# A mixture-of-experts stage: accumulating writes one by one, the shared expert's halves added in PSUM, and all low parts of weights on VectorE

## The reference, cut to the stage that changes

Five sublayers come before. The last one is a mixture of 32 experts with 8 chosen per token and a shared expert that always runs; `x` has 2 x 1024 tokens of 256 values.

## Time and profile before

| what | value |
|---|---|
| median of 3 runs | 2422.12 us (2420.09 to 2426.78) |
| the profiled execution's own time / its span | 2424.71 us / 2422.9 us |
| busy: PE, DVE, ACT, POOL | 2141.2, 1525.6, 1263.5, 1141.4 us |
| granted TensorE clock, mean of the span | 0.932 |
| PE idle before the up products (L3069), most for POOL's low parts (L3315) | 63.1 us, 61.7 of it |
| chain that ended last: POOL writes L3325, POOL low parts L3315 | 4%, 2% of the span |

### The profile page before, as it was taken

How to read it: one execution, slowest core, us unless ns; L and a number is a source line. 1 busy time by engine, 2 the same in 40 slices (tenths; PEclk the granted TensorE clock), 3 DMA queues, 4 the chain that set the end, 5 groups by cost and what they waited for, 6 DMA issues and landing times.

```text
span 2422.9 us, 66229 instructions
## 1 busy us (share of the span) xinstructions
PE 2141.2 (88%) x27363; PEld 1767.8 (73%) x27363; DVE 1525.6 (63%) x3375; ACT 1263.5 (52%) x3488; POOL 1141.4 (47%) x1215
## 2 busy tenths in 40 slices
PE   5899999999889999739996999999967979888896
PEld 4688888888767888638984666666646868777785
DVE  5877667776545665467753766656747756656564
ACT  4655554455226767405552766667542545445453
POOL 2344334442324443316874434201077677766666
PEclk9899999999999999859997999999887989989898
DMA  4010101011012000113534000000033756556654
GB/s 146 25 37 12 37 29 37 11 37 69 3 48 71 19 19 20 47 50 105 123 62 91 2 2 2 17 13 2 2 107 126 237 178 139 140 139 136 149 134 79
DMA packets 115724, 163.88 MB, mean 68 GB/s; under 512 B 31968, under 2 KB 92000, under 8 KB 114016
## 3 DMA queue, kind: packets, MB, share of 16 engines
q1 hardware_dynamic: 89024, 119.27, 15.8%
q0 software_dynamic: 26400, 40.39, 8.9%
HBM read 116.39 MB, written 43.23 MB: 66 GB/s over the span
## 4 chain that ended last, share of the span: by engine, by line
PE 63%; POOL 12%; issue 9%; DVE 9%; ACT 4%; DMA 2%; POOLq 0%; SPq 0%; DVEq 0%; ACTq 0%
PE bank L3069 9%; PE bank L1903 7%; PE bank L802 4%; POOL out L3325 4%; PE bank L1490 4%; PE bank L892 3%; PE bank L902 3%; PE bank L906 3%; POOL f_wp L3315 2%; PE bank L1571 2%; POOL blocks L501 2%; PE bank L2310 2%; DVE a_acc L1005 2%; PE bank L1555 1%; PE bank L1538 1%
## 5 line engine op out<-in xcount | busy, mean ns | idle before, releaser
L3069 PE MATMUL bank<-f_exT,f_wp 128*128 128x512 f32 (+1 forms) x1392 | 318.0, 380 | 63.1 <-POOL f_wp L3315 61.7
L3069 PEld LDWEIGHTS bank<-f_exT,f_wp 128*128 128x128 f32 x1392 | 245.0, 201 | 106.9 <-POOL f_wp L3315 64.9
L3315 POOL TENSOR_TENSOR f_wp<-wa,f_wp 128x768 fp32r<-128x768 f32 x96 | 189.5, 2067 | 104.7 <-ACT f_wp L3251 104.7
L1005 DVE SCALAR_TENSOR_TENSOR a_acc<-a_praw,a_convw,a_acc 128x256 f32<-128x256 f32 x345 | 198.5, 582 | 9.4 <-ACT a_acc L1150 1.2
L3069 PE MATMUL bank<-f_wp,f_Hp 128*128 128x256 f32 x1272 | 179.2, 289 | 10.4 <-DVE X L3228 9.8
L3069 PEld LDWEIGHTS bank<-f_wp,f_Hp 128*128 128x128 f32 x1272 | 167.6, 194 | 16.4 <-DVE X L3228 10.4
L3213 DVE TENSOR_TENSOR bank<-bank,f_G 128x512 f32<-128x512 f32 (+1 forms) x124 | 76.9, 620 | 154.2 <-PE bank L3069 154.1
L3325 POOL DMA_INDIRECT out<-f_Y,f_id x98 | 152.8, 1559 | 40.4 <-issue 35.5
L3274 ACT ACTIVATE f_G<-bank 128x512 f32<-128x512 f32 (+1 forms) x124 | 66.6, 537 | 188.7 <-PE bank L3069 188.4
L1088 DVE COPY_PREDICATED wa<-masks,bank 128x512 f32<-128x512 uint8 x128 | 93.5, 733 | 103.4 <-PE bank L906 103.2
L501 POOL DMA_INDIRECT blocks<-wa,wd x128 | 131.2, 1025 | 41.7 <-issue 39.1
(11 more groups left out here) (463 smaller groups left out, 5988.7 us busy)
## 6 DMA issues: line engine op xcount, KB each, us to landing
wa<-in_f_w SPq DMA_DIRECT2D x118, 384.0 KB, 3.4
wa<-in_c_w SPq DMA_DIRECT2D x64, 256.0 KB, 3.5
f_ex<-blocks SPq DMA_DIRECT2D x20, 584.0 KB, 4.5
wb<-grown SPq DMA_DIRECT2D x4, 1536.0 KB, 7.4
a_KQg<-grown SPq DMA_DIRECT2D x4, 1536.0 KB, 7.7
a_E<-decays SPq DMA_DIRECT2D x16, 256.0 KB, 4.2
f_ex<-blocks SPq DMA_DIRECT2D x9, 292.0 KB, 3.4
X<-in_x SPq DMA_DIRECT2D x4, 512.0 KB, 5.3
```

The costliest lines, as they stand in the source:

```text
L1005: i = v.e.scalar_tensor_tensor(A_, praw[:, c, :, j:j + BT_], convw[:, c, j:j + 1], A_, ALU.mult, ALU.add)
L3069: i = t.e.matmul(out_, lhsT[x], rhs[y], start=n == 0 and k == 0, stop=n == 2 and k == nk - 1, skip_group_check=True)
L3315: g.e.tensor_tensor(wp[:, 1], w, whole(wp[:, 0]), ALU.subtract).then_inc(split_done.sem, 1)
```

```diff
-            weight_of = lambda p: p // 4 if p < NSP else p - NSP + NSH
+            weight_of = lambda p: p % NSH if p < NSP else p - NSP + NSH
...
+            on_dve = lambda k: True
...
-            at_pass = {2: second[0:2], 3: second[2:4], 4: second[4:6], 5: second[6:8], 6: second[8:], 7: [("table",)]}
+            at_pass = {2: [("ln", "F", last)], 3: second[0:2], 4: second[2:5] + [("high", 3)], 5: second[5:8], 6: second[8:]}
+            at_pass.update({NSP + 1 + i: [("table", i)] for i in range(4)})
             late_sends = [("send", n, b) for b in range(NB4) for n in range(NTH, NT)]
-            order = [("split", 0), ("stat", "F", last), ("high", 0)] + sends[SENT_AHEAD:]
-            order += [("high", 1), ("norm", "F", last)]
-            for p in range(NP + LAG + 2):
-                if p == 1:
-                    order += [("ln", "F", last), ("high", 2)]
-                elif p == 2:
-                    order += [("high", 3)]
+            order = [("split", 0), ("high", 0), ("stat", "F", last), ("split", 1)] + sends[SENT_AHEAD:] + [("norm", "F", last)]
+            for p in range(NP + LAG + 6):
                 order += at_pass.get(p, [])
+                if p in (1, 2):
+                    order += [("high", p)]
...
-                t, j = tile_of(p - LAG - 1)
-                if t >= 0 and j == EB - 1:
-                    order += [("scatter", t)] + [s for s in late_sends if s[2] == t + 4]
+                t, j = tile_of(p - LAG - EB)
+                if 0 <= t < NTILE and j < slots[t] // P:
+                    order += [("scatter", t, j)]
+                    if j == 3:
+                        order += [s for s in late_sends if s[2] == t + 4]
...
+                elif what == "down" and s[1] < NSP and s[1] % NSH:
+                    before = ("down", s[1] - 1, s[2])
+                    at[s] = at[before]
+                    at[s].at[k] = at[s].at[("F",) + before]
...
             def split_made(e, k):
-                c = low_dve if k < EARLY else split_done
+                c = low_dve if on_dve(k) else split_done
...
                         t.wait_ge(pair(p)[1].emptied, pair(p)[1].at["F", "up", p])
-                        free(t, *s)
+                        part, parts_ = (p % NSH, NSH) if p < NSP else (0, 1)
+                        if part == 0:
+                            free(t, *s)
                         for m in range(2):
                             cols = slice((2 * half + m) * P, (2 * half + m + 1) * P)
                             i = three(t, b.ap[:, m * D:(m + 1) * D], (h[:, 0, cols], h[:, 1, cols]),
-                                      (wp[:, 0, 2 * D:3 * D], wp[:, 1, 2 * D:3 * D]), 0, 1)
-                        i.then_inc(b.filled, 1)
+                                      (wp[:, 0, 2 * D:3 * D], wp[:, 1, 2 * D:3 * D]),
+                                      part == 0 and (m == 0 or parts_ == 1), part == parts_ - 1)
+                        if part == parts_ - 1:
+                            i.then_inc(b.filled, 1)
...
-                        if k < EARLY:
+                        if on_dve(k):
                             v.wait_ge(high_done.sem, high_done.at[k,])
                             v.e.tensor_tensor(wp[:, 1], w, whole(wp[:, 0]), ALU.subtract).then_inc(low_dve.sem, 1)
...
-                        if t > 3:
-                            v.wait_ge(scattered, 16 * tiles_before[t - 3])
                         e_ = ex[t % 2]
-                        v.step(v.e.tensor_copy(ido[t % 4][:, 0:n], e_[:, 0:n, D + NE1]))
...
+                        if p < NSP and p % NSH < NSH - 1:
+                            continue
                         if p < NSP:
                             filled(v, *s)
-                            if p >= 4:
-                                emptied(v, "down", p - 4, half)
...
+                    elif what == "prep":
+                        t = s[1]
+                        n = slots[t] // P
+                        rows_arrived(c, t)
+                        if t > 3:
+                            c.wait_ge(scattered, 16 * tiles_before[t - 3])
+                        c.e.activation(ido[t % 4][:, 0:n], ex[t % 2][:, 0:n, D + NE1], ACT.Copy).then_inc(ids_ready.sem, 1)
...
                     elif what == "scatter":
-                        t = s[1]
-                        n = slots[t] // P
-                        downs_emptied(g, NSP + EB * t + EB - 1)
-                        g.wait_ge(prepared.sem, prepared.at[t,])
+                        _, t, m = s
+                        emptied(g, "down", NSP + EB * t + EB - 1, m // 2)
+                        g.wait_ge(ids_ready.sem, ids_ready.at[t,])
                         g.wait_ge(out_begun, 64)
                         if t:
                             g.wait_ge(scattered, 16 * tiles_before[t])
-                        for m in range(n):
-                            g.e.indirect_dma_start(out_rows, bass.IndirectOffsetOnAxis(ido[t % 4][:, m:m + 1], 0),
-                                                   Y[t % 2][:, m, :], None, bounds_check=B * T - 1,
-                                                   compute_op=ALU.add).then_inc(scattered, 16)
+                        g.e.indirect_dma_start(out_rows, bass.IndirectOffsetOnAxis(ido[t % 4][:, m:m + 1], 0),
+                                               Y[t % 2][:, m, :], None, bounds_check=B * T - 1,
+                                               compute_op=ALU.add).then_inc(scattered, 16)
```

More of the change, by code:

```diff
@@ L2877, in stage_f @@
             t_ = lambda name, shape, dt=F32: sb("f_" + name, shape, dt, ctx=sx)
-            NEX, NR, NWP, NH_, LAG, EARLY = NE1 + NSH, 4, 5, 3, 2, 22
+            NEX, NR, NWP, NH_, LAG, EARLY = NE1 + NSH, 4, 5, 3, 2, 28
             last = NT // 2 - 1
@@ L2904, in stage_f @@
             spare_in, out_begun, scattered = sem("f_spare_in"), sem("f_out_begun"), sem("f_scattered")
-            high_done, low_dve, split_done, x_high, x_low, hidden, high_ready, ex_high, prepared = (
+            high_done, low_dve, split_done, x_high, x_low, hidden, high_ready, ex_high, prepared, ids_ready = (
                 count(n) for n in ("high_done", "low_dve", "split_done", "x_high", "x_low", "hidden",
-                                               "high_ready", "ex_high", "prepared"))
+                                               "high_ready", "ex_high", "prepared", "ids_ready"))
             entries = sorted([((i + 0.5) / NBIG, i) for i in range(NBIG)] + [((i + 1) / NSMALL, NBIG + i) for i in range(NSMALL)])
@@ L2916, in stage_f @@
             tile_of = lambda p: divmod(p - NSP, EB)
-            weight_of = lambda p: p // 4 if p < NSP else p - NSP + NSH
-            first_pass = lambda k: 4 * k if k < NSH else k - NSH + NSP
-            last_pass = lambda k: 4 * k + 3 if k < NSH else k - NSH + NSP
+            weight_of = lambda p: p % NSH if p < NSP else p - NSP + NSH
+            first_pass = lambda k: k if k < NSH else k - NSH + NSP
+            last_pass = lambda k: NSP - NSH + k if k < NSH else k - NSH + NSP
             size = lambda p: 4 * P if p < NSP else slots[tile_of(p)[0]]
+            on_dve = lambda k: True
             halves = lambda p: size(p) // (2 * P)
             second = route_steps(1)
-            at_pass = {2: second[0:2], 3: second[2:4], 4: second[4:6], 5: second[6:8], 6: second[8:], 7: [("table",)]}
+            at_pass = {2: [("ln", "F", last)], 3: second[0:2], 4: second[2:5] + [("high", 3)], 5: second[5:8], 6: second[8:]}
+            at_pass.update({NSP + 1 + i: [("table", i)] for i in range(4)})
             late_sends = [("send", n, b) for b in range(NB4) for n in range(NTH, NT)]
-            order = [("split", 0), ("stat", "F", last), ("high", 0)] + sends[SENT_AHEAD:]
-            order += [("high", 1), ("norm", "F", last)]
-            for p in range(NP + LAG + 2):
-                if p == 1:
-                    order += [("ln", "F", last), ("high", 2)]
-                elif p == 2:
-                    order += [("high", 3)]
+            order = [("split", 0), ("high", 0), ("stat", "F", last), ("split", 1)] + sends[SENT_AHEAD:] + [("norm", "F", last)]
+            for p in range(NP + LAG + 6):
                 order += at_pass.get(p, [])
+                if p in (1, 2):
+                    order += [("high", p)]
                 if p == 6:
@@ L2941, in stage_f @@
                     order += [("up", p)]
-                for k in range(NW):
-                    if k and first_pass(k) - 2 == p:
+                for k in range(NSH, NW):
+                    if first_pass(k) - 2 == p:
                         order += [("split", k)]
@@ L2985, in stage_f @@
                     prepared.mark(s[1])
+                    ids_ready.mark(s[1])
                 elif what == "split":
                     high_done.mark(s[1])
-                    (low_dve if s[1] < EARLY else split_done).mark(s[1])
+                    (low_dve if on_dve(s[1]) else split_done).mark(s[1])
```

(57 more changed lines are left out.)

## The result

The kernel after takes 2345.96 us (median of 9 runs, 2339.03 to 2355.29), the kernel before 2421.1 us in the same comparison (10 runs, 2412.29 to 2431.26). The ratio is 0.9689, with a 95% interval of 0.9666 to 0.9712: faster by 3.1%, 75 us. The forecast was 2348 us, between 2326 and 2376.

What follows compares the result with a forecast made beforehand. It took GpSimd's queue of low parts and writes to bound the routed part; gains of 57 (pairs), 7 (lone tiles), about 10 (handover) and 0 to 5 us (shared expert) made about 75, hence 2348 us, between 2326 and 2376.

Steps and rivals of the forecast that it cites:

- GpSimd sets the pace: Routed part, last stage: GpSimd's low parts (2.06 us) and writes (1.55 us) share one queue, so TensorE waits; pair 34.32 us.
- The sum: Whole stage: pairs 57 us, lone tiles 7, handover about 10, shared expert 0 to 5; together about 75 us gained.
- the sixth (handover of the low parts to GpSimd): Routed tiles, where low parts went over to GpSimd: removing the dip (TensorE 37.30 of 50 us busy) gains about 10 us.
- The pair that was read: A 512-row and a 256-row routed tile together: from 34.3 to about 28 us; nine such pairs give 57 us.
- The seven lone tiles at 1 us each: Seven 512-row routed tiles outside the pairs: each gains 1 us, together 7 us.
- The allowance of 1.4 us a pair for VectorE: Routed pairs: 1.4 us each allowed for VectorE's small margin, within the forecast of about 28 us a pair.
- Clock: Routed pair: TensorE's granted clock was 0.90; at full clock its 29.59 us of busy time becomes 26.6 us.
- TensorE's floor for the pair: Routed pair: TensorE needs at least 29.59 x 0.90 = 26.6 us at full clock.
- VectorE has room: Routed pair: VectorE takes low parts at 0.95 us each, loses casts, and goes from 21.19 to about 25.7 us busy.
- the casts of row numbers: Routed pair: moving these index casts off VectorE saves it 3.1 us (1.8 and about 1.3 us).
- The shared expert's halves: Shared expert: summing halves in PSUM drops half of VectorE's adds, but the routing chain stays as long; 0 to 5 us.
- The end: End of the last stage: two writes behind each other, hardly changes.

## Why the prediction was right in time and partly wrong in cause

**The main cause.** In the kernel before, TensorE waited because GpSimd's queue put the four writes of a 512-row tile (1.55 us each) ahead of the next weight's low part, and after the longer of these waits TensorE ran for a while at half its clock: a wait of 4.73 us and the slow products behind it cost 7.3 us, and there were eight of that kind, of 4.73 to 4.87 us. Two separate changes each remove all or most of it: with the writes alone spread over the passes, low parts still on GpSimd, the kernel took 2360.45 us (ratio 0.9742); with the low parts alone moved to VectorE, writes still in a block, it took 2349.6 us (0.9681); with both and the rest of the change 2345.96 us (0.9689). The two gains don't add up, since they remove the same waits.

**GpSimd sets the pace: right, but through order and not through load.** The prediction read the wait of TensorE on low parts rightly and named the writes as what holds them up. It then gave the whole gain to taking the low parts off GpSimd and never priced the spreading of the writes. With the same work on GpSimd (24.2 us busy a pair) and only the order changed, a pair of tiles (one of 512 rows, one of 256) fell from 34.32 to 28.46 us. This is the step of the prediction that failed: it took the freeing of the engine for what was needed, where 24.09 us of work in 34.32 already said that the engine had room.

**The sum: right in total, by terms that were off both ways.** The total was forecast at 75 us and measured at 75, and that is in part luck. From the first routed product (1878.88 us before, 1881.65 after) to the end the profile has 2422.9 - 1878.88 = 544.0 us before and 2347.2 - 1881.65 = 465.6 after, a gain of 78.5 us. Tile by tile, from VectorE's first step on a tile's hidden part (L3219 before, L3229 after) to the same step of the next tile, it comes out so:

| tiles | before, us | after, us | gain | forecast |
|---|---|---|---|---|
| first five | 89.75 | 93.17 | -3.4 | 0 |
| the sixth (handover of the low parts to GpSimd) | 31.85 | 18.89 | 13.0 | 10 |
| the other 23 | 399.05 | 328.80 | 70.3 | 57 + 7 = 64 |

The pair that was read, forecast at about 28 us, took 27.33. The seven lone tiles at 1 us each were mis-sized: low parts moved in 15 tiles of 512 rows and nine of 256, so beside nine pairs there are six, the handover tile among them. The one that was read went from 18.81 to 17.78 us, but three later 512-row tiles, in which TensorE had not waited for low parts before, went from about 15.96 to 16.46, while one behind a 256-row tile, with a wait of 4.74 us, went from 23.50 to 17.00. So the gain came from the tiles with a wait. That the first five tiles got longer was not in the sum; no run isolates why. The allowance of 1.4 us a pair for VectorE was too wide: TensorE is idle for 0.35 us of a pair.

**Clock: right.** TensorE's floor for the pair, 26.6 us, was worked out as busy time times granted clock, and it is busy 26.98 us after. A wait of 4.73 us was followed by 12 products at a granted clock of 0.50, which took 5.49 us and not 2.94: a third of what the wait cost came after it. Behind three of the four waits of 2.1 us the clock stayed at 1.00. The Trainium skill, "TensorE: Matmul & The Clock Gate", Part 1, says that the array's clock is halved or full according to how busy it has been; the profile agrees, 0.50 behind the gap of 4.73 us and 1.00 where TensorE is fed.

**VectorE has room: right, but one entry of its account was misread.** VectorE was forecast at 25.7 us a pair and is at 24.73. The prediction booked the casts of row numbers, 3.1 us a pair, as a gain of moving them to ScalarE. Put back on VectorE in the kernel after, they take 0.167 us each, and the kernel takes 2351.38 us, no different. They were long because GpSimd made low parts at the same moment: in the kernel before, 22 of 29 started inside a low part on GpSimd and ended within 0.03 us after it, and with all low parts on VectorE none was over 0.24 us. When they were taken away while GpSimd still made them, the next instruction with both inputs in SBUF took 1.9 us in their place, not 0.29. The Trainium skill, "SBUF — State Buffer", section "Who interferes with whom", says that a VectorE instruction with two SBUF inputs contends with a GpSimd instruction that reads SBUF; the trace agrees for this instruction.

**The shared expert's halves: forecast at 0 to 5 us, worth about nothing.** VectorE's adds to `X` fell from 11.4 to 5.7 us, but the routed part begins no sooner. The last product of the stage before starts at 1794.09 us before and 1796.55 after, the first routed product at 1878.88 and 1881.65: the stretch between is 0.3 us longer. Near its end TensorE waited 7.73 us for an add to `X` before, and it waits 7.95 us for the rows of the first tile to arrive after; so the wait passed from the adds to the rows, which fits the prediction's reason that the routing chain there stays as long. A VectorE step of the routing (L421) moved from 1828.51 to 1834.98 us with the steps that were put a pass later, which may hold the rows back. This was read from the two traces; no run isolated it.

**The end: right.** From the end of the last write on GpSimd to the end of the span it is 6.7 us before (from 2416.25) and 6.8 after (from 2340.39), and the two last writes stand behind each other in both.

## What to carry to other kernels

When an engine that is far from full is named as the releaser of a wait, look at what stands ahead of the awaited instruction in its queue before moving work off it: here 24 us of work in 34 was enough to stall TensorE, and taking turns instead of a block recovered about three quarters of the loss with the work left where it was. Count what a wait costs TensorE with the slow clock behind it. When a tiny instruction lasts ten times its shortest, look for what another engine runs at that moment; moving the tiny instruction may only hand the delay to the next one.

## What the runs showed of the hardware

A write issued by GpSimd takes longer when it starts while VectorE is making a low part. The timeline of GpSimd in the kernel before with all low parts on VectorE:

```profile
2097.05 2.13 POOL L3325 DMA_INDIRECT out<-f_Y,f_id  x1 [8.65 <-DVE f_Y L3238]
2099.48 2.03 POOL L3325 DMA_INDIRECT out<-f_Y,f_id  x1 [0.30 <-issue]
2101.81 2.30 POOL L3325 DMA_INDIRECT out<-f_Y,f_id  x1 [0.30 <-issue]
2104.42 1.55 POOL L3325 DMA_INDIRECT out<-f_Y,f_id  x1 [0.31 <-issue]
```

VectorE's timeline in the same stretch:

```profile
2096.78 0.96 DVE L3180 TENSOR_TENSOR f_wp<-wa,f_wp 128x768 fp32r<-128x768 f32 x1
...
2099.14 0.95 DVE L3180 TENSOR_TENSOR f_wp<-wa,f_wp 128x768 fp32r<-128x768 f32 x1
...
2101.74 0.95 DVE L3180 TENSOR_TENSOR f_wp<-wa,f_wp 128x768 fp32r<-128x768 f32 x1
...
2105.69 0.95 DVE L3180 TENSOR_TENSOR f_wp<-wa,f_wp 128x768 fp32r<-128x768 f32 x1
```

The first three writes start inside a low part and take 2.03 to 2.30 us; the fourth starts clear of one and takes 1.55. So it is for all 98 writes of this kernel: the 32 that start inside a low part take 1.56 to 2.30 us, and each ends about 1.42 us after that low part does, while the other 66 take 1.54 to 1.63. The mean over all 98 is 1.715 us here and 1.554 where only the writes were spread and GpSimd made the low parts. What it costs in time was not tried; GpSimd was idle for 8.65 us ahead of the first of these writes, so it had time to spare. That it is the reading of SBUF by both engines that collides was not tried by itself.
